# The second down product of each sorted block as three split products

### What does this kernel compute?

```python
def _L0_ffn_ref(x, gate_w, gate_bias, shared_gw, shared_dw, up_w, down_w):
    TOPK = 2
    N_EXPERTS = 8
    B, T, C = x.shape                       # 8, 112, 512
    xf = x.reshape(-1, C)
    yg = xf @ shared_gw.T
    y, g = jnp.split(yg, 2, axis=-1)
    shared = jax.nn.silu(g) * y @ shared_dw.T
    scores = jax.nn.sigmoid(xf @ gate_w.T)
    _, topk_idx = jax.lax.top_k(scores + gate_bias, TOPK)
    w = jnp.take_along_axis(scores, topk_idx, axis=-1)
    w = w / jnp.sum(w, axis=-1, keepdims=True)
    out = jnp.zeros_like(xf)
    for e in range(N_EXPERTS):
        we = jnp.sum(jnp.where(topk_idx == e, w, 0.0), axis=-1)
        gu = xf @ up_w[e].T
        g_e, u_e = jnp.split(gu, 2, axis=-1)
        h = jax.nn.silu(g_e) * u_e          # 352 hidden values
        out = out + h @ down_w[e].T * we[:, None]
    return (shared + out).reshape(B, T, C)
```

### Which lines change?

The second part of the down product becomes three split products, as the third was. Its high weights are rounded by ScalarE, at the end of its pass for the block, and its low weights are made by GpSimd, behind the low parts of the up weights. Both lie in the part of the shared down buffers that the blocks did not use. The hidden values' second and third parts are now rounded together, and their low parts are made by one instruction of VectorE.

```diff
-        h3_hi, h3_lo = v["h3_hi"], v["h3_lo"]
-        THIRD = slice(UNIT_W - D, UNIT_W)
+        h23_hi, h23_lo = v["h23_hi"], v["h23_lo"]
+        SECOND, THIRD = slice(UNIT_W - 2 * D, UNIT_W - D), slice(UNIT_W - D, UNIT_W)
+        second_hi, second_lo = down_hi[:, 2 * D:3 * D], down_lo[:, 2 * D:3 * D]
...
# GpSimd
-            for u in range(1, LAST_U + 1):
-                up_low(u)
+            def second_low(j):
+
+                u = j + 1
+                pool.wait_ge(xs["second_hi_done"], j + 1)
+                pool.tensor_tensor(second_lo, raw[u % RING][:, SECOND], second_hi.bitcast(F32),
+                                   ALU.subtract).then_inc(xs["second_lo_done"], 1)
+
+            up_low(1)
+            for j in range(NB):
+                up_low(j + 2)
+                second_low(j)
...
# ScalarE
+            def second_high(j):
+
+                u = j + 1
+                act.wait_ge(xs["y_ready"], TILES + j)
+                act.copy(second_hi, raw[u % RING][:, SECOND]).then_inc(xs["second_hi_done"], 1)
+
             def hidden_out(j):
 
                 act.wait_ge(xs["h_turned"], j + 1)
-                act.copy(hT[:], et_ps[:, 1, 0:2 * P]).then_inc(xs["hT_done"], 1)
-                act.copy(h3_hi[0:rest], et_ps[0:rest, 1, 2 * P:3 * P]).then_inc(xs["h3_hi_done"], 1)
+                act.copy(h23_hi[:], et_ps[:, 1, P:3 * P]).then_inc(xs["h23_hi_done"], 1)
+                act.copy(hT[:], et_ps[:, 1, 0:P]).then_inc(xs["hT_done"], 1)
...
                 hidden_out(j)
                 third_high(j)
+                second_high(j)
...
# VectorE
-                dve.wait_ge(xs["h3_hi_done"], j + 1)
-                dve.tensor_tensor(h3_lo[0:rest], et_ps[0:rest, 1, 2 * P:3 * P], h3_hi[0:rest].bitcast(F32),
-                                  ALU.subtract).then_inc(xs["h3_lo_done"], 1)
+                dve.wait_ge(xs["hT_done"], j + 1)
+                dve.tensor_tensor(h23_lo[:], et_ps[:, 1, P:3 * P], h23_hi[:].bitcast(F32),
+                                  ALU.subtract).then_inc(xs["h23_lo_done"], 1)
...
# TensorE, block_down
-                for c in range(2):
-                    w = slice(DC * CHUNK + c * D, DC * CHUNK + (c + 1) * D)
-                    pe.matmul(ey_ps[:, n % 2, :], hT[:, c * P:(c + 1) * P], raw[u % RING][:, w], start=(c == 0), stop=False)
-                pe.wait_ge(xs["h3_lo_done"], j + 1)
+                bank = ey_ps[:, n % 2, :]
+                pe.matmul(bank, hT[:], raw[u % RING][:, DC * CHUNK:DC * CHUNK + D], start=True, stop=False)
+                pe.wait_ge(xs["h23_lo_done"], j + 1)
                 pe.wait_ge(xs["third_lo_done"], j + 1)
                 third = slice(j % 2 * D, (j % 2 + 1) * D)
-                three_products(pe, ey_ps[:, n % 2, :], h3_hi[0:rest], h3_lo[0:rest], down_hi[0:rest, third], down_lo[0:rest, third],
-                               False, True).then_inc(xs["y_ready"], 1)
+                three_products(pe, bank, h23_hi[0:rest, P:2 * P], h23_lo[0:rest, P:2 * P], down_hi[0:rest, third], down_lo[0:rest, third],
+                               False, False)
+                pe.wait_ge(xs["second_lo_done"], j + 1)
+                three_products(pe, bank, h23_hi[:, 0:P], h23_lo[:, 0:P], second_hi, second_lo, False, True).then_inc(xs["y_ready"], 1)
```

More of the change, by code:

```diff
@@ L194, in expert_views @@
     blocks = [("x_nat", [2, D], F), ("xb_hi", [D], F32R), ("xb_lo", [D], F32R),
-              ("h_blk", [HPAD], F), ("hT", [2 * P], F), ("h3_hi", [P], F32R), ("h3_lo", [P], F32R), ("logitsT", [TOK], F), ("score", [TILES, E], F), ("chosen", [TILES, E], F),
+              ("h_blk", [HPAD], F), ("hT", [P], F), ("h23_hi", [2 * P], F32R), ("h23_lo", [2 * P], F32R), ("logitsT", [TOK], F), ("score", [TILES, E], F), ("chosen", [TILES, E], F),
               ("onehot", [2, TILES, E], F), ("weighed", [2, TILES, E], F), ("picked", [TILES, E], F32R), ("slot_of", [TILES, E], F),
@@ L1012, in cross_and_experts @@
             up_ready silu_done mul_done h_hi_done h_lo_done h_turned
-            hT_done h3_hi_done h3_lo_done third_hi_done third_lo_done y_ready y_taken y_stored combined stored""".split()
+            hT_done h23_hi_done h23_lo_done second_hi_done second_lo_done third_hi_done third_lo_done y_ready y_taken y_stored combined stored""".split()
         names_x += [f"{part}_{k}_loaded" for part in ("up", "down") for k in range(1, RING)]
@@ L2198, in turn_hidden @@
                     pe.wait_ge(xs["hT_done"], j)
-                    pe.wait_ge(xs["h3_lo_done"], j)
+                    pe.wait_ge(xs["h23_lo_done"], j)
                 for c in range(HC):
```

### Where does the old version spend its time?

The page is one execution under the profiler, slowest core; times in us unless marked ns, Lnnn a source line. Parts: engine busy times, 40 slices in busy tenths (PEclk is TensorE's granted clock), DMA queues, the critical chain, the costliest instruction groups (busy, mean ns, idle before and its releaser), DMA issues.

```text
span 1044.3 us, 20310 instructions
## 1 busy us (share of the span) xinstructions
PE 1018.9 (98%) x7021; PEld 910.0 (87%) x7021; DVE 722.6 (69%) x1496; ACT 536.6 (51%) x1075; POOL 532.7 (51%) x515
## 2 busy tenths in 40 slices
PE   8999999999999999999999999999999999999997
PEld 8856678999999999999999999999987888888885
DVE  4268876776767767767776776766886476666648
ACT  5355555555545455455555554554553356676610
POOL 1257767745534634643634634634474545544544
PEclk9999999999999999999999999999999999999999
DMA  8100114324333233323223233234220779999843
GB/s 279 83 32 2 61 39 153 143 109 157 116 108 114 99 107 111 101 109 116 96 111 115 94 117 109 98 118 136 98 90 1 286 282 386 387 393 399 294 119 113
DMA packets 45273, 153.46 MB, mean 147 GB/s; under 512 B 3768, under 2 KB 4792, under 8 KB 42144
## 3 DMA queue, kind: packets, MB, share of 16 engines
q1 hardware_dynamic: 42976, 145.38, 38.6%
q0 software_dynamic: 2240, 7.34, 2.1%
HBM read 130.04 MB, written 22.66 MB: 146 GB/s over the span
## 4 chain that ended last, share of the span: by engine, by line
PE 72%; POOL 5%; DVE 4%; issue 3%; ACT 1%; DMA 1%; POOLq 0%; DVEq 0%; ACTq 0%
PE xa_y_ps L86 6%; PE xa_y_ps L88 5%; PE xa_y_ps L87 5%; PE ex_raw_gu_ps L86 4%; PE ex_raw_gu_ps L88 4%; PE ex_raw_gu_ps L87 4%; PE xa_c_ps L1990 4%; PE xa_c_ps L1986 4%; PE xa_c_ps L1985 3%; PE ex_raw_ey_ps L2212 3%; PE xa_turn_ps L2067 3%; PE xa_turn_ps L2023 3%; PE front_k_ps L86 3%; PE front_k_ps L88 3%; PE front_k_ps L87 3%
## 5 line engine op out<-in xcount | busy, mean ns | idle before, releaser
L1300 POOL TENSOR_TENSOR xa_probs<-xa_probs,xa_inv_sum 112x750 f32<-112x750 f32 x63 | 97.9, 1553 | 75.5 <-DVE xa_inv_sum L1640 75.5
L1589 DVE TENSOR_TENSOR xa_kT_lo<-xa_turn_ps,xa_kT_hi 128x750 fp32r<-128x750 f32 x63 | 59.2, 939 | 99.9 <-ACT xa_kT_hi L1388 99.8
L1285 POOL TENSOR_TENSOR k_ms<-k_ss,sum_eps 125x6 f32<-125x6 f32 x63 | 12.6, 200 | 210.8 <-DVE k_ss L1605 210.8
L1985 PE MATMUL xa_c_ps<-xa_probsT_hi,xa_nat 125*128 125x224 f32 x384 | 92.3, 274 | 2.7 <-ACT xa_probsT_hi L1404 2.7
L1986 PE MATMUL xa_c_ps<-xa_probsT_hi,xa_nat 125*128 125x224 f32 x384 | 92.3, 275 | 0.0
L1404 ACT CAST xa_probsT_hi<-xa_turn_ps 125x672 fp32r<-125x672 f32 x62 | 44.6, 720 | 87.2 <-PE xa_turn_ps L2067 87.2
L1288 POOL TENSOR_TENSOR k_inv<-k_ms,neg_half 125x6 f32<-125x6 f32 x63 | 83.5, 1325 | 8.3 <-POOL k_ms L1285 6.7
L1410 ACT ACTIVATE xa_probs<-xa_scores_ps,xa_bias,xa_q_scale 112x375 f32<-112x375 f32 x126 | 82.8, 663 | 5.9 <-DVE xa_bias L1615 4.7
L1985 PEld LDWEIGHTS xa_c_ps<-xa_probsT_hi,xa_nat 125*128 125x128 f32 x384 | 73.6, 192 | 3.5 <-issue 3.1
L1986 PEld LDWEIGHTS xa_c_ps<-xa_probsT_hi,xa_nat 125*128 125x128 f32 x384 | 73.5, 191 | 0.5
L86 PE MATMUL front_k_ps<-land_xa_wk_hi,land_xa_ctx 128*125 128x256 f32 x252 | 71.4, 283 | 1.6 <-DVE front_k_hat L1632 1.2
(11 more groups left out here) (423 smaller groups left out, 3545.0 us busy)
## 6 DMA issues: line engine op xcount, KB each, us to landing
xa_nat<-ctx_split SPq DMA_DIRECT2D x56, 750.0 KB
ex_raw_raw<-in_w_units SPq DMA_DIRECT2D x15, 1408.0 KB, 8.2
ex_raw_raw<-in_w_units SPq DMA_DIRECT2D x15, 768.0 KB
land_ex_raw<-in_w_units SPq DMA_DIRECT2D x8, 1408.0 KB, 8.3
land_ex_raw<-in_w_units SPq DMA_DIRECT2D x8, 768.0 KB, 8.0
ctx_split<-xa_nat SPq DMA_DIRECT2D x8, 750.0 KB
sorted_x<-ex_raw_y_sb SPq DMA_DIRECT2D x7, 768.0 KB, 10.6
ex_raw_x_nat<-sorted_x SPq DMA_DIRECT2D x21, 256.0 KB, 8.6
```

What stands on the lines that cost most here:

```text
L1300: pool.tensor_tensor(probs[0:T, u % 2], probs[0:T, u % 2], inv_sum[0:T, u % 2, :].unsqueeze(2).broadcast_to([T, 2, KV]), ALU.mult).then_in ...
L1589: dve.tensor_tensor(kT_lo[:, :, 0:KV], turn_ps[:, :, 0:KV], kT_hi[:, :, 0:KV].bitcast(F32), ALU.subtract).then_inc(sem["kT_lo_done"], 1)
L1985: pe.matmul(c_view[:, c], nat[0:KT, u % 2, 0, at], probsT_hi[0:KT, :, cols], start=(t == 0), stop=False)
```

### How long did it take before?

| | |
|---|---|
| median of three runs | 1049.61 us |
| profiled execution, its own time | 1046.03 us |
| its span | 1044.3 us |
| PE, DVE, ACT, POOL busy, share of the span | 98%, 69%, 51%, 51% |
| blocks: first and last start of a plain down product | 854.7 and 997.5 us |
| PE, DVE, ACT, POOL busy in 860 to 920 us | 60.00, 38.92, 40.92, 30.59 us |
| granted clock, DMA share, DMA rate in 860 to 920 us | 1.00, 1.01, 387 GB/s |
| GpSimd's low part of one up chunk (128x704), mean | 1763 ns |
| ScalarE waiting for the hidden transposes, 860 to 985 us | 38.9 us in 18 waits |

### What was predicted before the run?

The ScalarE-GpSimd chain into TensorE's up product was to bind: twice 7.06, less 0.1 slack, less 0.17 saving, plus 0.65 rounding, 7.24 us per block, 3.7 us more over 20 periods; forecast 1053.0 us, range 1047.5 to 1057.5 us.

### What happened to the run time?

New time over old: 1.0094, so slower.

The kernel after took 1058.89 us (median of 4 runs, 1058.27 to 1059.44) beside 1049.67 us for the kernel before (4 runs, 1045.9 to 1049.75). The ratio is 1.0094, 95% interval 1.0073 to 1.0115: about 9 us slower. The prediction was 1053.0 us with 1057.5 us as its upper end, so the time is outside the range. Slower by over 0.5% had been given a chance of 0.33.

A forecast was written before the change was run, and what follows sets the result against it.

The forecast's parts named there:

- TensorE's saving: Down product per block: two plain records (0.86 us) go, three split ones (0.69 us) come; 0.17 us less, 3.5 us in 21 blocks.
- 0.1 us to spare: Chain from hidden transposes through ScalarE and GpSimd to the up product: about 0.1 us of slack before TensorE must wait.
- ScalarE's rounding in the chain: New rounding of 512 columns ahead of the up chunks: 0.63 us, entered as 0.65 us, spread over two block periods.
- falls into its 3.57 us of idle time and should cost nothing: GpSimd's new subtraction of low down weights, an estimated 1.3 us per block, fits its idle time at no cost.
- DMA as a floor: DMA in the blocks, fully busy at 387 GB/s: no new limit at a longer period, but making less gain likelier.
- The other side, 1046.1 us: Chain slack is larger than GpSimd's spans show, or ScalarE runs ahead: TensorE's whole 3.5 us arrives; no separate chance given.

### Why was the prediction wrong?

**The main cause.** The change costs about 9 us because two small delays stand in one tight chain: ScalarE rounds, VectorE and GpSimd subtract, TensorE starts the up product. One is ScalarE's new rounding of the second down part ahead of the up weights. The other is a collision of GpSimd's new subtraction with VectorE's subtractions. (A chunk is one of the four 128x704 pieces of a block's up weights; VectorE makes the low parts of the first two, and "GpSimd's pair" are those of the last two.) Time per block, from the third block to the twentieth (17 steps):

| kernel | us per block | step |
|---|---|---|
| before | 7.045 | |
| change without rounding and subtraction | 6.968 | -0.077: cheaper products |
| and with the subtraction alone | 6.968 | 0.000 |
| and with the rounding alone | 7.216 | +0.248: rounding |
| after, with both | 7.462 | +0.246: collision |
| after, subtraction on VectorE | 7.221 | collision gone |

A step of ScalarE or GpSimd in this chain counts by half per block, because the chain spans two blocks. The sum is +0.417 us per block, 8.3 us in 20 steps, of 8.8 us by which the stretch of the blocks grew. The remaining 0.4 us lies in the first and last steps.

**TensorE's saving: about right in size, but hardly to be had.** The forecast was 0.17 us less work per block from two plain records of 0.43 us against three split products of 0.23 us. In the changed kernel with rounding and subtraction both taken away behind the first block (below: with neither step), the short blocks took 6.84 us, 0.20 us less than 7.04. On the average of all blocks only 0.077 us arrived, since the chain was already at its limit in the kernel before. The chain of two blocks contains one down product of TensorE, so 0.17 us in two blocks, 0.085 us per block, was all that it could give back. The prediction gave the chain 0.1 us to spare, from GpSimd's end at 913.73 to the up product's start at 913.88. But where TensorE plainly waited for GpSimd, it started 0.14 us behind it too (916.19 to 916.33, and 918.89 to 919.03 in the kernel after). That gap is the handover itself, and the spare time was nil.

**ScalarE's rounding in the chain: right in mechanism.** Put at 0.65 us and spread over two blocks, with the slack and the saving taken off, it was to give 7.24 us per block (its terms give 7.25; added to the 1049.61 us of before, its 3.7 us make 1053.3 and not 1053.0; neither slip matters here). Without GpSimd's subtraction a block took 7.216 us and the kernel 1052.25 us, 0.75 us under the 1053.0 us forecast for everything. The term was a little large (ScalarE's up chunks moved by 0.52 us) and the slack a little generous: the two errors nearly cancelled. With the measured terms, twice 7.045, less 0.17, plus 0.52, the same sum gives 7.22 us, and with the 0.51 us of the collision 7.47, beside 7.216 and 7.462 measured.

**GpSimd's subtraction "falls into its 3.57 us of idle time and should cost nothing": this step failed.** GpSimd had the time, as the trace after shows: it was idle for 0.75 us between the new subtraction and its up chunks. But the subtraction, 904.90 to 906.20 us, ran when VectorE's first up chunk began at 905.53. That chunk took 1.41 us instead of 0.88, ended behind GpSimd's release at 906.20 by 0.74 us, and pushed VectorE's second chunk into GpSimd's first, which took 2.36 us instead of 1.83. GpSimd's pair took 4.0 us instead of 3.5 in every block from 860 to 985 us, and TensorE waited longer for it in every second block. Three runs show it. With the subtraction taken away behind the first block the time was 1052.25 us instead of 1058.89. With it made on VectorE, nothing left out, it was 1052.49 us. With it kept on GpSimd but early enough (no rounding ahead of it), the kernel took 1047.81 us and a block 6.968 us, exactly as without it.

The Trainium skill, page "SBUF — State Buffer", section "Who interferes with whom", states the rule: a VectorE instruction with two SBUF inputs contends with a GpSimd instruction that reads SBUF. It calls the pair of ports that the two engines share an exclusive lock, and says that the order of issue decides who is blocked. The traces agree: the later one of each pair lost nearly the whole overlap (VectorE 0.53 of 0.67 us, GpSimd 0.68 of 0.81 us against the 1.68 us of its undisturbed chunk). The section also says that a VectorE instruction with at most one SBUF input, outside the 2-port modes, does not contend. The trace of the kernel without the rounding agrees, with a PSUM copy at 0.69 us and a subtraction from PSUM at 0.43 us under GpSimd's subtraction. What the subtraction would cost hung on what VectorE did beside it and not on a count of idle time. The kernel before already showed the effect: of a pair of GpSimd chunks, the one that met VectorE took 1.83 us and the other 1.69 us.

**DMA as a floor: not reached.** It was busy at 387 GB/s before, and the prediction took it for no limit at a longer block, but for a brake on any gain. In the kernel with neither step it moved 396 GB/s in 920 to 985 us, and blocks of 6.84 us occurred. The view of waits shows no engine waiting for a DMA in the blocks, 860 to 985 us.

**The other side, 1046.1 us,** needed a chain with slack. There was none. Even with neither new step the kernel took 1048.27 us; by an estimate from its one long block step, about 1 us of that belongs to the rounding and the subtraction that it kept for the first block.

### What carries over to other kernels?

Idle time of GpSimd isn't always free time: lay its SBUF work beside VectorE's timeline, and count nearly the full overlap as lost wherever VectorE reads two SBUF tiles. A delay can travel through it twice, first to VectorE and then back to GpSimd's next instruction. And before a saving on a fully busy TensorE is counted, look how long ahead of its start its inputs are done: a gap of 0.15 us was no slack at all, only the handover, and a second limit lay right under the first.

### What did the runs show of the hardware?

- Where both subtract SBUF tiles, the one that starts second, VectorE or GpSimd, lost the overlap less about 0.13 us in the three overlaps measured: 0.53 of 0.67, 0.68 of 0.81, and in the kernel before 0.15 of 0.28 us.
- From GpSimd's recorded end to the start of the TensorE product that waits for it 0.14 us passed, in two kernels (the changed one, and the one with neither new step).
- Executions of the kernel before differ by up to 6 us (28 runs: 1045.71 to 1051.79 us). In two profiles of it the blocks took 140.5 us each, and the stretch behind them 53.2 and 57.0 us, so these two differ in a stretch that the change doesn't touch. In the slower one ScalarE sits there for up to 6 us with no releaser that the profile can name; the cause wasn't found.
